# A recommendation tower: gathers of 4 fields x 32 samples, pair products laid out by TensorE

## The diff under test

One gather now brings 4 fields of 32 samples, so that eight gathers make a block of 32 samples, and 16 buffers for gathered rows replace 32. ScalarE's copy of the turned values puts the fields of a sample side by side (16-byte pieces). The products are 32 by 32, four side by side in the columns of TensorE. VectorE takes the wanted values by one predicated copy per block into a buffer that was zeroed once; per 64 samples, 32 products with columns of the identity lay them out in PSUM, and one addition brings in the context and writes z. The context and the bias of layer 1 no longer have products of their own. The context array in the device's memory grows from 38 KB to 1 MB. Tiles are 128, 128, 128, 64 and 64 samples. No engine has a loop. The order of samples is changed on the host.

In the order of TensorE, a block of eight gathers is taken so: the turns of its first four gathers, then the layers of an earlier tile (layer 1 one block after the tile's end, layer 2 two, layer 3 three blocks after it), the products of the block before, and the other four turns. In the last block, layers 2 and 3 of the tile before the last come around the turn of gathers 124 and 125. After the last turn come the products of the last block (64), the lay-out of its 64 samples (32 products) and layers 1 to 3 of those samples.

```diff
-            def gather_tile(t, first):
...
+            for g in range(GATHERS):
+                if g >= X_SLOTS:
+                    pool.wait_ge(turned, STEP_OF[g - X_SLOTS] + 1)
+                nc.gpsimd.indirect_dma_start(
+                    x[:, g % X_SLOTS, :], None, tables,
+                    bass.IndirectOffsetOnAxis(rows_sb[:, g:g + 1], 0)).then_inc(gathered[g % X_SLOTS], 16)
...
+            def dots(b):
+                pe.wait_ge(xt_ready, STEP_OF[(b + 1) * BLOCK_GATHERS - 1] + 1)
+                if b >= 2:
+                    pe.wait_ge(pairs_ready, b - 1)
+                for g in range(BLOCK_GROUPS):
+                    for h in range(HALVES):
+                        for s in range(GROUP):
+                            ins = xt[:, h, b * BLOCK + g * GROUP + s, :]
+                            last_one = nc.tensor.matmul(
+                                dots_ps[b % 2][s * FIELDS:(s + 1) * FIELDS, g * FIELDS:(g + 1) * FIELDS],
+                                ins, ins, start=(h == 0), stop=(h == HALVES - 1))
+                last_one.then_inc(dots_done, 1)
+
+            def lay_out(k):
+                pe.wait_ge(pairs_ready, (k + 1) * BANK_BLOCKS)
+                if k >= 2:
+                    pe.wait_ge(z_ready, k - 1)
+                columns = pairs[k % 2][:, :, :].rearrange("p g f -> p f g")
+                wide = COLS * BANK_GROUPS
+                for s in range(GROUP):
+                    for upper in (True, False):
+                        begin = s * FIELDS + (UPPER if upper else 0)
+                        for q in range(QUARTERS):
+                            first = q * COLS + (UPPER if upper else 0)
+                            last_one = nc.tensor.matmul(
+                                laid_ps[k % 2][q * FIELDS:(q + 1) * FIELDS, s * wide:(s + 1) * wide],
+                                ident[:, begin:begin + FIELDS], columns[:, first:first + COLS, :],
+                                start=upper, stop=not upper)
+                last_one.then_inc(laid, 1)
...
+            for b in range(BLOCKS):
...
+                if b > 0:
+                    dots(b - 1)
+                if b == BLOCKS - 1:
...
+                if b > 0 and b % BANK_BLOCKS == 0:
+                    lay_out(b // BANK_BLOCKS - 1)
+            dots(BLOCKS - 1)
+            lay_out(BANKS - 1)
...
+            def copy_turned(i):
+                act.wait_ge(turned, i + 1)
+                for at, g in enumerate(range(*STEPS[i])):
+                    b, o = divmod(g, BLOCK_GATHERS)
+                    source = turned_ps[i % 2][:, at * HALVES * P:(at + 1) * HALVES * P]
+                    last_one = nc.scalar.copy(
+                        xt[:, :, b * BLOCK:(b + 1) * BLOCK, o * QUAD:(o + 1) * QUAD],
+                        source.rearrange("p (h s f) -> p h s f", h=HALVES, f=QUAD))
+                last_one.then_inc(xt_ready, 1)
...
-                nc.vector.stream_shuffle(merged[b % 2][:, :, :, :], columns[:, :, :, 0:UPPER],
-                                         rotation).then_inc(shuffled, 1)
...
-                lay_out(nc.vector.tensor_copy, b, in_last, share_dve).then_inc(z_by_dve, 1)
+                nc.vector.copy_predicated(
+                    pairs[k % 2][:, half * BLOCK_GROUPS:(half + 1) * BLOCK_GROUPS, :], mask,
+                    dots_ps[b % 2][:, 0:BLOCK_GROUPS * FIELDS].rearrange("p (g f) -> p g f", f=FIELDS)
+                ).then_inc(pairs_ready, 1)
...
+                nc.vector.tensor_tensor(to, source, dense_sb[:, k, :, :, :], ALU.add).then_inc(z_ready, 1)
```

More of the change, by code:

```diff
@@ L24, with build @@
 FIELDS = 32
-PER_GROUP = P // FIELDS
-UPPER = FIELDS // 2
[L27 to L57, removed]
+SAMPLES = 512
+DIM = 256
+HALVES = DIM // P
+QUAD = 4
+BLOCK = P // QUAD
+BLOCKS = SAMPLES // BLOCK
+BLOCK_GATHERS = FIELDS // QUAD
+GATHERS = BLOCKS * BLOCK_GATHERS
+X_SLOTS = 16
+STEPS = tuple((g, g + 2) for g in range(0, GATHERS - 2, 2)) + ((GATHERS - 2, GATHERS - 1), (GATHERS - 1, GATHERS))
+STEP_OF = {g: i for i, step in enumerate(STEPS) for g in range(*step)}
+GROUP = P // FIELDS
+BLOCK_GROUPS = BLOCK // GROUP
+BANK_BLOCKS = 2
+BANK_GROUPS = BANK_BLOCKS * BLOCK_GROUPS
+BANK_SAMPLES = BANK_GROUPS * GROUP
+BANKS = SAMPLES // BANK_SAMPLES
+UPPER = FIELDS // 2
+QUARTERS = 4
+COLS = UPPER // QUARTERS
+TILE_BANKS = (2, 2, 2, 1, 1)
+TILES = len(TILE_BANKS)
+FIRST_BANK = tuple(sum(TILE_BANKS[:i]) for i in range(TILES))
+TILE = 2 * BANK_SAMPLES
+TILE_OF = tuple(t for t in range(TILES) for _ in range(TILE_BANKS[t]))
+def build(nc, tables, rows, kept, w1, dense, b1, w2, b2, w3, y):
+    hid1 = w1.shape[1] // COLS
     n1 = hid1 // P
@@ L72, in sem @@
             return ctx.enter_context(nc.semaphore(name))
[L74 to L86, removed]
+        rows_in = sb("rows_in", [P, BLOCK_GATHERS + GATHERS], I32)
+        rows_sb = sb("rows_sb", [P, GATHERS], I32)
+        ident = sb("ident", [P, UPPER + P])
+        x = sb("x", [P, X_SLOTS, DIM])
+        xt = sb("xt", [P, HALVES, SAMPLES, FIELDS])
         w1_sb = sb("w1_sb", [P, COLS, hid1])
-        dense_sb = sb("dense_sb", [dense_rows, HALF + samples])
-        w1_dense_sb = sb("w1_dense_sb", [dense_rows, hid1])
         w2_sb = sb("w2_sb", [P, n1, hid2])
+        kept_sb = sb("kept_sb", [P, FIELDS], I32)
+        pairs = [sb(f"pairs{i}", [P, BANK_GROUPS, FIELDS]) for i in range(2)]
+        dense_sb = sb("dense_sb", [P, BANKS, GROUP, COLS, BANK_GROUPS])
+        z = [sb(f"z{i}", [P, COLS, TILE]) for i in range(2)]
+        b1_sb = sb("b1_sb", [P, n1])
         b2_sb = sb("b2_sb", [P, n2])
@@ L135, in build, with tile_samples, tile_start @@
         y_ready = sem("y_ready")
[L136 to L140, removed]
         y_stored = sem("y_stored")
         block = ctx.enter_context(nc.Block())
+        last = TILES - 1
+        weight_dmas = 5
+        def tile_samples(t):
+            return TILE_BANKS[t] * BANK_SAMPLES
+        def tile_start(t):
+            return FIRST_BANK[t] * BANK_SAMPLES
@@ new lines, in h1_out, with h2_out, y_out @@
+        def h1_out(t, n):
+            if t == last:
+                return (h1_ps, turned_ps[0], turned_ps[1], dots_ps[BLOCKS % 2])[n][:, 0:tile_samples(t)]
+            return h1_ps[:, n * P:n * P + tile_samples(t)]
+        def h2_out(t, n):
+            if t == last:
+                return (h2_ps, dots_ps[1 - BLOCKS % 2])[n][:, 0:tile_samples(t)]
+            return h2_ps[:, n * P:n * P + tile_samples(t)]
+        def y_out(t):
+            if t == last:
+                return laid_ps[BANKS % 2][0:1, 0:tile_samples(t)]
+            return h2_ps[0:1, n2 * P:n2 * P + tile_samples(t)]
@@ L145, in _, with before1, before2 @@
+        def before1(t):
+            return t * n1
+        def before2(t):
+            return t * n2
         @block.sync
         def _(sp):
[L147 to L151, removed]
+            sp.dma_start(rows_in[:, :], rows).then_inc(rows_loaded, 16)
+            sp.dma_start(kept_sb[:, :], kept).then_inc(kept_loaded, 16)
+            sp.dma_start(dense_sb[:, :, :, :, :].rearrange("p b s c g -> p (b s c g)"), dense).then_inc(dense_loaded, 16)
+            sp.dma_start(w1_sb[:, :, :], w1.rearrange("p (c n) -> p c n", c=COLS)).then_inc(weights_loaded, 16)
@@ L188, in _ @@
         @block.tensor
         def _(pe):
[L190 to L234, removed]
-                pe.wait_ge(gathered[p], (t + 1) * 16)
-                pe.wait_ge(xt_ready, t * TILE_PAIRS + p - 1)
-                turn_group(p, 0, last_xt_ps[0]).then_inc(last_turned, 1)
-                dots(t, p - 1, False)
-                pe.wait_ge(gathered[p + 1], (t + 1) * 16)
-                turn_group(p, 1, last_xt_ps[1]).then_inc(last_turned, 1)
-                for q in range(2):
-                    pe.wait_ge(last_xt_ready, q + 1)
-                    last = group_dots(p, q)
-                last.then_inc(dots_done, 1)
@@ L268, in layer2, with turn @@
-            def layer2(t, first, n):
-                if n == 0:
-                    pe.wait_ge(h1_ready, t + 1)
-                    if not first:
-                        pe.wait_ge(y_ready, t)
-                for c in range(n1):
-                    last = nc.tensor.matmul(h2_ps[:, n, :], w2_sb[:, c, n * P:(n + 1) * P], h1[:, c, :],
-                                            start=(c == 0), stop=(c == n1 - 1))
-                if n == n2 - 1:
-                    last.then_inc(l2_done, 1)
+            def turn(i):
+                if i >= 2:
+                    pe.wait_ge(xt_ready, i - 1)
+                for at, g in enumerate(range(*STEPS[i])):
+                    pe.wait_ge(gathered[g % X_SLOTS], (g // X_SLOTS + 1) * 16)
+                    for h in range(HALVES):
+                        to = (at * HALVES + h) * P
+                        last_one = nc.tensor.transpose(turned_ps[i % 2][:, to:to + P],
+                                                       x[:, g % X_SLOTS, h * P:(h + 1) * P], ident[:, UPPER:])
+                last_one.then_inc(turned, 1)
```

(211 more changed lines are left out.)

222 lines of the change are left out of this document (58 added, 164 removed).

## The program it belongs to

```python
e = jnp.stack([tbl_0[ids[:, 0]], ..., tbl_31[ids[:, 31]]], axis=1)   # [512, 32, 256]
dots = jnp.einsum('bnd,bmd->bnm', e, e)
z = dots[:, iu, ju]                     # pairs i < j, 496 of them
h = jnp.concatenate([z, dense_ctx], axis=1)                          # [512, 512]
h = jnp.maximum(h @ W_top1 + b_top1, 0.0)                            # 512 -> 512
h = jnp.maximum(h @ W_top2 + b_top2, 0.0)                            # 512 -> 256
y = h @ W_top3                                                       # 256 -> 1
```

## The kernel as it stood

| what | value |
|---|---|
| time, median of 3 runs | 178.05 us (177.95 to 178.08) |
| span of the profiled execution | 181.6 us |
| GpSimd | busy 122.2 us (67%), 128 gathers of 949 ns, each after 0.30 us of issue |
| gather, from issue to landing | 2.8 us, median |
| TensorE | busy 132.5 us (73%), 1636 matmuls |
| VectorE / ScalarE | busy 82.0 us / 87.6 us |
| granted TensorE clock, 126 to 168 us / 168 to 182 us | 0.80 / 1.00 |
| end of the last copy into y's row | 180.02 us |

### One profiled run, no edit

One profiled execution on the slowest core, in us unless ns is written; L12 is line 12 of the kernel. 1 busy time (PEld: TensorE's weight loads), 2 busy tenths in 40 slices (PEclk: granted clock), 3 DMA queues, 4 the chain that ended last, 5 costly groups with the idle time before them and its releaser, 6 DMA issues.

```text
span 181.6 us, 4622 instructions
## 1 busy us (share of the span) xinstructions
PE 132.5 (73%) x1636; PEld 106.6 (59%) x1636; DVE 82.0 (45%) x410; ACT 87.6 (48%) x296; POOL 122.2 (67%) x134
## 2 busy tenths in 40 slices
PE   0037868999629867898649658999529666799975
PEld 0035746778517645786527447889307545588775
DVE  1000856005981864007963663007973873204663
ACT  0015758223871957125584856116763954414640
POOL 2777777777777777777777777777777777771000
PEclk9999987999985999999987997899957999657999
DMA  4943433334434333333343333433334334331000
GB/s 117 336 118 97 117 99 105 114 95 116 107 100 116 98 107 112 96 114 108 101 116 95 107 109 93 116 104 98 114 95 113 110 92 117 100 106 58 4 0 4
DMA packets 7063, 18.72 MB, mean 103 GB/s; under 512 B 2532, under 2 KB 2660, under 8 KB 6919
## 3 DMA queue, kind: packets, MB, share of 16 engines
q0 software_dynamic: 6144, 16.79, 32.1%
q1 hardware_dynamic: 902, 1.73, 2.8%
HBM read 18.50 MB, written 0.00 MB: 102 GB/s over the span
## 4 chain that ended last, share of the span: by engine, by line
POOL 32%; PE 29%; issue 15%; DMA 13%; DVE 7%; ACT 2%; POOLq 1%; DVEq 0%; ACTq 0%
POOL x L180 32%; DMA x<-tables,tile_rows 12%; PE xt_ps L206 10%; PE dots_ps L228 8%; PE h_ps L263 7%; DVE z L356 3%; PE h_ps L256 2%; PE dots_ps L320 1%; DMA ids_sb<-ids 1%; DVE merged L428 1%; DVE z_last L356 1%; PE h_ps L282 1%; DVE merged L423 1%; ACT z_last L356 1%; ACT xt L387 1%
## 5 line engine op out<-in xcount | busy, mean ns | idle before, releaser
L180 POOL DMA_INDIRECT x<-tables,tile_rows x128 | 121.5, 949 | 41.2 <-issue 33.5
L206 PE MATMUL xt_ps<-ident,x 128*128 128x128 f32 x256 | 47.8, 316 | 32.9 <-DMA x<-tables,tile_rows 30.2
L387 ACT COPY xt<-xt_ps 128x512 f32<-128x512 f32 x63 | 36.5, 586 | 68.3 <-PE xt_ps L206 67.9
L206 PEld LDWEIGHTS xt_ps<-ident,x 128*128 128x128 f32 x256 | 30.8, 156 | 39.9 <-DMA x<-tables,tile_rows 21.9
L228 PE MATMUL dots_ps<-xt 128*64 128x64 f32 x1024 | 48.8, 245 | 4.3 <-ACT xt L387 3.5
L356 DVE COPY z<-merged 32x16 f32<-32x16 f32 x252 | 49.3, 196 | 4.0
L228 PEld LDWEIGHTS dots_ps<-xt 128*64 128x64 f32 x1024 | 39.7, 153 | 16.5 <-issue 7.8
L356 ACT COPY z<-merged 32x16 f32<-32x16 f32 x196 | 42.2, 215 | 5.1 <-DVE merged L428 2.5
L263 PE MATMUL h_ps<-z,w_sb 128*128 128x128 f32 x128 | 22.9, 312 | 0.7 <-ACT z L356 0.6
L423 DVE LOAD_MASK_SELECT merged<-dots_ps x32 | 0.3, 10 | 48.2 <-PE dots_ps L228 45.2
L263 PEld LDWEIGHTS h_ps<-z,w_sb 128*128 128x128 f32 x128 | 18.8, 214 | 3.0 <-DVE z L356 0.9
(11 more groups left out here) (35 smaller groups left out, 23.0 us busy)
## 6 DMA issues: line engine op xcount, KB each, us to landing
x<-tables,tile_rows POOLq DMA_INDIRECT x128, 2.8
w_sb<-w_slots SPq DMA_DIRECT2D x1, 1024.0 KB
w_sb<-w SPq DMA_DIRECT2D x1, 512.0 KB
ids_sb<-ids SPq DMA_DIRECT2D x1, 64.5 KB, 1.9
dense_sb<-dense SPq DMA_DIRECT2D x1, 38.2 KB
w_dense_sb<-w_dense SPq DMA_DIRECT2D x1, 34.0 KB
upper_sb<-upper SPq DMA_DIRECT2D x1, 8.0 KB, 1.8
b_sb<-b SPq DMA_DIRECT2D x1, 1.0 KB
```

The lines of the kernel that those rows point to most:

```text
L180: nc.gpsimd.indirect_dma_start(x[:, k, :], None, tables, bass.IndirectOffsetOnAxis(tile_rows[:, k:k + 1], 0)).then_inc(landed, 16)
L206: last = nc.tensor.transpose(out[:, q, h, :], x[:, 2 * p + q, h * P:(h + 1) * P], ident[:, :])
L387: nc.scalar.copy(xt[:, p % XT_SLOTS, :, :, :], xt_ps[p % 2][:, :, :, :]).then_inc(xt_ready, 1)
```

## Timing with the edit

The edit cost 4.3% of the run time.

The changed kernel takes 185.62 us (median of 4 runs, 184.54 to 185.77), the kernel before 178.0 us (177.66 to 178.08): 1.0429 times as long, 95% interval 1.0387 to 1.047, or 7.6 us slower. One thing is needed to read the traces beside these times: the kernel before has executions near 178 us and others near 183 us, the comparisons go by the first, and its traced execution, by its span of 181.6 us, was one of the second.

A forecast was written before the change was run, and what follows sets the result against it. GpSimd's gathers, then the tail, were taken as the bound: landing at 166.2 us plus 9.7 us of tail gave span 175.9, 172.4 us timed, and with nearly 1 us taken back 173.2 us, range 171.2 to 176.2.

The forecast's parts named there:

- the stream of gathers: GpSimd: 128 gathers of unchanged size, 1.25 us each; last begins at about 163.4 us and lands 2.8 us later, at 166.2.
- The starting point: Whole kernel: traced span of before 181.6 us; new span near 175.9, 5.7 less, taken as 172.4 us in timed runs.
- the 15.4 us behind the landing of the last gather: End of the kernel before, in its trace: the part after the last gather's landing, 15.4 us, which alone can move.
- The backlog of TensorE: End of the kernel before: TensorE behind, layer 1 products and a turn still from 168.1 to 170.1 us; the change removes this.
- an allowance of 0.9 us: Whole time: lay-out from strided columns and a lower granted clock take back nearly 1 us, moving 172.4 to 173.2 us.
- TensorE's backlog at the last turn: After the last gather lands at 166.2 us: TensorE about 0.3 us behind, then the turn, 0.4 us.
- The prices in the serial tail: After the last turn: copies, products, lay-out, addition, layers 1 to 3, store and semaphores; with delay and turn, 9.7 us in all.
- Layer 1: Serial tail, last 64 samples: 16 products at half of the 112 ns width, 1.2 us.
- the rest up to the end of layer 2: Serial tail after layer 1: relu and layer 2, 0.9 us.
- the lay-out: Serial tail on TensorE: 32 lay-out products at the 30 ns of the tail's small ones, 1.0 us.
- the block's products: Last block, after the last turn: 64 products at 30 ns, 1.9 us.
- The rival of the forecast: Context and unrolled instructions delay gathers (2 us) or starve TensorE; half clock doubles 5 us of tail products: about 180 us; slower 0.08.

## Looking back

### Why the prediction was wrong

The forecast was 173.2 us and faster; 185.6 us was measured, and slower. What it said of the stream of gathers held: 128 gathers at 1.25 us, the last one beginning at 162.1 us where 163.4 was forecast, and neither the 1 MB of context nor the missing loops delayed it. The error of 12.4 us is in three steps.

**The starting point.** It took the difference between the traced span (181.6 us) and the median time (178.05 us) as a fixed offset of 3.5 us to be subtracted. In all runs with both numbers, of either kernel, the time is 1.8 to 1.9 us above the span; by that the traced execution took about 183.4 us. The forecast span of 175.9 us was thus a time of 177.7, and the 15.4 us behind the landing of the last gather that it wanted to save from were about 10 us (a span of 176.3 less a landing near 166, if the gathers end as in the trace) in the executions that count. The backlog of TensorE, which the change was to take away, was read from the same trace. There the granted clock was 0.53 from 155 to 166 us, and every four transposes took 1.12 us against 0.66 later. How much of this backlog an execution of 178 us has was not seen. This step accounts for 5.4 us of the error; the other two for 2.7 and 5.2 us, of which an allowance of 0.9 us had been made.

**TensorE's backlog at the last turn.** It forecast TensorE 0.3 us behind the landing, with the last turn done at 166.9 us. The last gather landed near 164.9 us, 1.3 us earlier than forecast, and the turn was done at 169.6, 4.7 us behind it. The sum had no term for layers 1 and 2 of the fourth tile, though the changed order puts both into the last block; they took 3.7 and 1.9 us, just before the last turns. With three quarters of these two layers' products left out the kernel took 181.94 us, 3.7 us less.

**The prices in the serial tail.** From the last turn to the end it forecast 9.0 us, and 14.2 passed. Layer 1 was 3.8 us against 1.2, the rest up to the end of layer 2 1.8 against 0.9, the lay-out 2.3 us plus a stop of 0.64 against 1.0, the block's products 1.3 against 1.9. (Its 1.2 for layer 1 is not its own sum either: 16 products at half of 112 ns are 0.9.) Two readings were wrong. One product in the program is two matmul instructions in the trace (16 products of layer 1 are the 32 instructions of L233), and the forecast multiplied products by the price of an instruction. For the block's products this was hidden by luck: they are 128 instructions and not 64, but at 10 ns and not 30. And it halved the price for half the samples: an instruction with 128 weight columns takes 112 ns with 64 samples just as with 128 (16 in 1.79 us for both). The Trainium skill, page TensorE: Matmul & The Clock Gate, section LDWEIGHTS (loading the stationary operand), gives the time of a weight load in ns as the number of weight columns divided by 1.2, whatever the rows; for 128 columns that would be an estimated 107 ns. The trace agrees: an instruction with 128 weight columns took 112 ns, with 64 samples as with 128. The kernel before had its last 64 samples in pairs of 64 weight columns, 30 ns an instruction, and the forecast used that very price for the new kernel's lay-out (31 ns an instruction there, but 64 instructions and not 32), while the change had given the halves up for the layers. The Trainium skill, page TensorEngine Tiling (Array Packing), section When to Use Tiling, names two-fold column tiling for 64 columns; the trace agrees: with both 64-sample tiles in halves of 64 columns, side by side, layer 1 of the fourth tile went from 3.79 to 2.08 us. With the halves put back in the last tile, on top of the kernel with the fourth tile's layers cut, the time went from 181.94 to 179.51 us.

**The main cause of the measured outcome**, then: the pace was and is that of the gathers, so what was taken off VectorE (82 to 21 us) and ScalarE (88 to 42 us) buys nothing, while behind the last gather 21.7 us follow instead of 13.1. Two pieces of TensorE's work fill that stretch. The fourth tile's layers, run between the last gathers and their turns, cost 3.7 us (shown by leaving most of them out), and the last tile's layers with 128 weight columns for 64 samples cost 2.4 us more than in halves (shown by halving the columns). By the ratios to the kernel before, measured beside each run, the two are 3.4 and 2.2 us, and 2.0 remain of the 7.6.

The first figure is less firm than it looks. In the trace with the fourth tile's layers cut, 2.3 us lie before the last turn; 1.4 us lie behind it, 1.0 of them in the last lay-out, which ran without the stop that the change's trace has. With the last tile in halves as well, at a granted clock of 1.00 from 160 to 168 us, the last turn was 3.65 us earlier than in the change. And it is what these layers cost where they stand, not what the change added: the kernel before does layers 1 and 2 of its last full tile near the last gathers too, in pieces of at most eight instructions between the turns. What they cost in its executions of 178 us was not seen.

The 1.5 to 2.0 us that remain are not explained by a run. The way from the last copy of turned values to z is longer, 6.0 us in the change (169.63 to 175.62, with the stop of 0.64) and 5.4 in the kernel with both edits (165.98 to 171.41), against 3.5 before (172.33 to 175.87). Less the 1.1 us by which the gathers end earlier that is 1.4 or 0.8 us. From the first product of the last layer 1 with z to the end, the kernel with both edits takes 5.7 us, as the one before does. How far TensorE of the kernel before is behind at its last turn in an execution of 178 us is open, and with it the rest.

The rival of the forecast, a slower kernel by delayed gathers and half clock in the tail, gave 180 us for other reasons than those found: gathers were not delayed, and the tail's clock was 1.00.

### What to carry to other kernels

Where a stream sets the pace, count only what stands behind its last item: the work of the engines in the tail, and what the tail's engine still has queued when that item lands. Go through the order of instructions for it, and give every layer that stands there a term of the sum. Before summing from a trace, check that the traced execution is one of those the median is made of: span and time of the same execution belong together, and here a span above the median time was the warning. Count instructions of the trace, not products of the program. A product with 128 weight columns cost the same here for 64 samples as for 128; for a small last tile, split the weight columns so that products run side by side, or do not make the tile small (with four tiles of 128 the last turn came 2.1 us earlier in the trace, though the times did not settle the gain). And when leaving work out gives the time that was expected, look in the trace where the gain is: part of it can be a stop that did not happen.

### What the runs showed of the hardware

All three traced executions of the kernel before (spans 180.9 to 181.6 us) had a granted clock of 0.80 from 126 to 168 us. Whether its executions near 178 us keep the full clock there was not seen.

In the changed kernel a block's 128 product instructions with 32 weight columns took 1.3 us, 10 ns each, and the 64 lay-out instructions with 32 weight columns and 64 moving ones 1.97 us, 31 ns each. In layer 1 an instruction with 64 weight columns took 30 to 32 ns, one with 128 took 112 to 116. All of these are at a granted clock of 1.00.

TensorE stops at times with nothing to wait for: 0.64 us in the middle of the last lay-out of the change, 1.24 and 0.75 us with the layers of both 64-sample tiles in column halves, none behind 168 us with four tiles of 128, other than the addition. What these stops are is open. The queue that loads instructions brought 24 packets (0.39 MB) in the unrolled kernel and 10 (0.16 MB) in the one with loops. One came between 171.5 and 172 us, shortly before the stop of 0.64 us, but in the whole execution TensorE stopped only twice other than for the addition. The stops are no price of the unrolled stream alone: over the whole span the rows put 2.7 us of TensorE's idle time before transposes down to issue in the kernel with loops, and 1.9 us before products and lay-out in the one without (1.3 and 0.6, leaving out the wait for the addition); these were read from one trace each. The Trainium skill, page Runtime: NRT & Kernel Launch, section Instruction fetch mechanics, says that crossing a block of instructions is mostly hidden and that a taken branch can stall. The two sums do not contradict it, but no run here ties a stop to either.
